# A four-layer graph network: two node stages between and behind edge loops, reordered

**Profiler page.** One profiled execution on the slowest core, in us unless ns is written; L12 is line 12 of the kernel. 1 busy time (PEld: TensorE's weight loads), 2 busy tenths in 40 slices (PEclk: granted clock), 3 DMA queues, 4 the chain that ended last, 5 costly groups with the idle time before them and its releaser, 6 DMA issues.

```text
span 4360.9 us, 64519 instructions
## 1 busy us (share of the span) xinstructions
PE 2809.7 (64%) x19184; PEld 2226.4 (51%) x19184; DVE 1762.3 (40%) x4651; ACT 893.8 (20%) x1063; POOL 2538.1 (58%) x2590
## 2 busy tenths in 40 slices
PE   3688888888766667667667668999953333333334
PEld 2566666666645666666666543444443333333333
DVE  6444444444456666666666550000032222222223
ACT  2222222222234233333333240000031111111111
POOL 2677777777735666766666620000057777777774
PEclk7888888888877777777777769999975555555556
DMA  2444444444327988888898937667423333333333
GB/s 78 122 105 105 111 105 106 105 109 105 97 73 144 208 214 218 223 208 215 221 209 215 212 104 244 224 203 231 149 76 102 101 102 102 106 101 102 101 102 95
DMA packets 713905, 627.24 MB, mean 144 GB/s; under 512 B 437441, under 2 KB 632548, under 8 KB 706050
## 3 DMA queue, kind: packets, MB, share of 16 engines
q1 hardware_dynamic: 598706, 443.78, 38.4%
q0 software_dynamic: 79968, 163.93, 14.9%
q10 hardware_dynamic: 35184, 18.96, 1.5%
HBM read 406.23 MB, written 123.87 MB: 122 GB/s over the span
## 4 chain that ended last, share of the span: by engine, by line
PE 22%; POOL 16%; DMA 14%; issue 11%; DVE 4%; ACT 1%; POOLq 0%; DVEq 0%; ACTq 0%; PEldq 0%
POOL GA L652 16%; DMA GA<-table,idx 13%; PE PS L1715 11%; PE PS L1478 4%; PE PS L1624 4%; DVE POOLED L1392 2%; PE PS L1744 1%; PE PS L1443 1%; PE PS L1463 0%; DVE POOLED L1269 0%; DMA parts<-POOLED 0%; PE PS L1457 0%; PE PS L1444 0%; DVE POOLED L1331 0%; ACT POOLED L888 0%
## 5 line engine op out<-in xcount | busy, mean ns | idle before, releaser
L652 POOL DMA_INDIRECT GA<-table,idx x1666 | 1587.6, 953 | 646.0 <-issue 602.6
L1478 PE MATMUL PS<-OH,POOLED 128*128 128x64 f32 x3332 | 588.8, 350 | 705.4 <-ACT POOLED L952 704.9
L652 POOL DMA_INDIRECT GA<-src_table,idx x833 | 791.6, 950 | 291.2 <-issue 260.8
L1478 PEld LDWEIGHTS PS<-OH,POOLED 128*128 128x128 f32 x3332 | 562.9, 263 | 728.0 <-ACT POOLED L952 712.4
L862 ACT ACTIVATE H<-PS 128x1344 f16<-128x1344 f32 x357 | 362.2, 1040 | 777.6 <-PE PS L1624 776.7
L1624 PE MATMUL PS<-POOLED,HLO 128*128 128x154 f16 (+5 forms) x5831 | 497.5, 255 | 35.8 <-ACT H L862 27.9
L1478 PE MATMUL PS<-OH,GA 128*128 128x64 f32 x1666 | 295.3, 350 | 338.6 <-DMA GA<-table,idx 337.3
L642 POOL TENSOR_TENSOR ln_root<-ln_var,neg_half 128x7 f32<-128x7 f32 x35 | 57.0, 1629 | 749.3 <-DVE ln_var L986 749.1
L1715 PE MATMUL PS<-POOLED 128*128 128x512 f16 (+1 forms) x2340 | 480.0, 369 | 10.5 <-DMA POOLED<-parts 10.5
L1624 PEld LDWEIGHTS PS<-POOLED,HLO 128*128 128x128 f16 x5831 | 461.2, 116 | 46.2 <-ACT H L862 36.2
L1478 PEld LDWEIGHTS PS<-OH,GA 128*128 128x128 f32 x1666 | 280.5, 262 | 352.5 <-issue 330.5
(11 more groups left out here) (201 smaller groups left out, 2842.4 us busy)
## 6 DMA issues: line engine op xcount, KB each, us to landing
edge_counts<-HT SPq DMA_DIRECT2D x60, 1568.0 KB
POOLED<-edge_counts SPq DMA_DIRECT2D x60, 896.0 KB, 4.5
POOLED<-edge_counts SPq DMA_DIRECT2D x60, 672.0 KB, 3.9
POOLED<-in_edge_attr SPq DMA_DIRECT2D x119, 256.0 KB
GA<-table,idx POOLq DMA_INDIRECT x1666
POOLED<-in_dst_rows SPq DMA_DIRECT2D x118, 224.0 KB, 3.7
POOLED<-in_edge_attr_t SPq DMA_DIRECT2D x118, 224.0 KB
POOLED<-in_edge_attr SPq DMA_DIRECT2D x118, 192.0 KB
```

The source lines that it names most:

```text
L652: pool.indirect_dma_start(out=GA[b][:, g, :], out_offset=None, in_=table, in_offset=bass.IndirectOffsetOnAxis(ap=idx[b][:, g:g + 1], axis= ...
L1478: last = mm(agg, rows[:, g, :], OH[b][:, g, :], start=(g == 0), stop=(g == TG - 1))
```

**Starting point.**

| What | Value |
|---|---|
| Profiled execution | 4362.67 us, span 4360.9 us |
| TensorE busy | 2809.7 us (64%) |
| VectorE busy | 1762.3 us (40%) |
| ScalarE busy | 893.8 us (20%) |
| GpSimd busy | 2538.1 us (58%) |
| Gathers from a table (L652), 1666 of them | 1587.6 us, 953 ns each |
| First node stage | 1213.9 to 1336.5 us |
| From the end of the last gather | 4295.3 to 4360.9 us |

**Reference program.**

```python
# layer 0: edge messages through three products, mean by destination, node update, layer norm
agg = segment_sum(msgs, dst) / (count + 1e-08)
u = gelu(concatenate([h, agg], -1) @ uW1 + ub1)
y = u @ uW2 + ub2 + h
x = x + (y - mean(y)) / sqrt(var(y) + 1e-05) * gamma + beta
# layer 1 then reads table1 = relu(layernorm(x)), scaled by 1/sqrt(degree)
...
# layer 3
msg = silu(h[src] + edge_attr)
h4 = h + segment_sum(msg, dst) / maximum(cnt, 1.0)[:, None]
x = x + h + silu(h4 @ W1 + b1) @ W2 + b2
```

**Modification.** The two sweeps behind layer 0 become one, with longer lags; the table for layer 1 has two staging buffers, and its turned copy uses other PSUM banks. The counts are inverted ahead of the last edge group instead of behind it. In layer 3, the node steps of chunk k are put between groups of the edge loop once no later group can add into that chunk; to make sure of it, each group's window position is raised to at least a floor (`least_low`). The last chunk's steps follow the loop. The bias of layer 3's second product moves from GpSimd to a product with a row of ones on TensorE. The general path (edges outside their window; a test on all engines) moves ahead of the loop.

```diff
+LAG_TURN1 = 7
+SLACK_NODES = 42
+CHUNK_GROUP = [-(-((k + 1) * CN + SLACK_NODES) * E // (N * GE)) for k in range(NCH - 1)]
+CHUNK_PAIR = [-(-g // 2) - 1 for g in CHUNK_GROUP]
+LAG_IN, LAG_HIDDEN, LAG_ACT, LAG_OUT = 1, 2, 3, 4
+CHUNK_LAST = [2 * t + 2 for t in CHUNK_PAIR]
...
+        table_stage1 = [table_stage, A3[1]]
...
-        def over_groups(eng, body):
-
-            last = GROUPS // 2 - 1
+        def over_groups(eng, body, *between):
+
+
+            last, first = GROUPS // 2 - 1, 1
             for c in range(2):
                 body(At(c, c, 0, c))
-            with eng.Fori(1, last) as t:
-                for b in range(2):
-                    body(At(2 * t + b, b, t, None))
+            after = sorted((CHUNK_PAIR[k] + lag, k, i) for i, (lag, _) in enumerate(between) for k in range(NCH - 1)
+                           if CHUNK_PAIR[k] + lag < last)
+            for t_after, k, i in after + [(last - 1, None, None)]:
+                if first <= t_after:
+                    with eng.Fori(first, t_after + 1) as t:
+                        for b in range(2):
+                            body(At(2 * t + b, b, t, None))
+                    first = t_after + 1
+                if k is not None:
+                    between[i][1](k, k % 2, lambda n, k=k: k >= n)
             for c in range(2 * last, GROUPS):
                 body(At(c, c % 2, c // 2, c))
+            for lag, stage in between:
+                for k in range(NCH - 1):
+                    if CHUNK_PAIR[k] + lag >= last:
+                        stage(k, k % 2, lambda n, k=k: k >= n)
+            for lag, stage in between:
+                stage(NCH - 1, (NCH - 1) % 2, lambda n: NCH - 1 >= n)
...
 # SyncE
-            sp.wait_ge(acc_done[0], 1)
+            sp.wait_ge(e0["x1_win"], GROUPS)
+            sp.wait_ge(e0["onehot_t"], GROUPS)
...
-            over_chunks(sp, (0, counts1))
...
-                sp.dma_start(node_rows(table1, k), table_stage[:, :, :]).then_inc(n1c["stored"], 16)
-            over_chunks(sp, (0, table1_out))
+                sp.dma_start(node_rows(table1, k), table_stage1[b][:, :, :]).then_inc(tables_stored[b], 16)
+            over_chunks(sp, (0, counts1), (7, table1_out))
...
-            over_chunks(sp, (0, counts4), (4, result))
+            for b in range(2):
+                counts4(b, b, lambda n: False)
+            over_groups(sp, edges3, (LAG_IN + 1, lambda k, b, had: counts4(k + 2, b, had)), (LAG_OUT + 1, result))
...
 # GpSimd
+            for k, (a, z) in enumerate(zip([0] + CHUNK_LAST, CHUNK_LAST + [GROUPS])):
+                pool.memset(least_low[:, a:z], float(k * CN)).then_inc(consts, 1)
...
+            gather_general(x3, table3)
             gather(e3["idx"], table3, e3["msg_in"])
-            gather_general(x3, table3)
-
-
-            def bias4(k, b, had):
-                add_row(k, r_sb2, n4["b_added"])
-            pool.wait_ge(n3["h_added"], NCH)
-            over_chunks(pool, (0, bias4))
...
 # ScalarE
-            over_chunks(act, (0, act1))
...
-            over_chunks(act, (0, apply1), (2, apply_table1), (3, self_loop1))
+            over_chunks(act, (8, self_loop1), (1, act1), (3, apply1), (6, apply_table1))
...
-            over_chunks(act, (0, act4))
+            over_groups(act, edges3, (LAG_ACT, act4))
...
 # VectorE
-            v.tensor_copy(low_row[:, :], LOW_ROW).then_inc(low_copied, 1)
+            v.tensor_tensor(low_row[:, :], LOW_ROW, least_low[:, :], ALU.max).then_inc(low_copied, 1)
...
             def edges0(a):
                 b, c = a.b, a.c
+                if a.known == LAST:
+                    invert_counts()
...
-            over_chunks(dve, (0, agg1), (1, residual1))
-
-
-
-            dve.wait_ge(n1a["y"], NCH)
...
-            over_chunks(dve, (1, scale_shift(n1b)), (0, statistics1), (3, scale_shift(n1c, dinv1)), (2, x1_sum))
+            over_chunks(dve, (0, agg1), (1, residual1), (2, scale_shift(n1b)), (1, statistics1), (5, scale_table1),
+                        (4, x1_sum))
...
             def hh4(k, b, had):
+                if k == NCH - 1:
+                    add_window(e3, GROUPS - 1, True)
+                    dve.wait_ge(e3["added"], GROUPS)
+                else:
+                    dve.wait_ge(e3["added"], CHUNK_LAST[k])
...
-            over_chunks(dve, (0, hh4), (2, x4_sum))
+            over_groups(dve, edges3, (LAG_IN, hh4), (LAG_OUT, x4_sum))
...
 # TensorE
-            over_chunks(pe, (1, update1), (0, messages1), (1, output1))
...
-                turn(4, table_stage).then_inc(n1c["turn"], 1)
-            pe.wait_ge(st["copied"], 1)
-            over_chunks(pe, (0, turn1))
+                turn(2, table_stage1[b]).then_inc(n1c["turn"], 1)
+            over_chunks(pe, (0, messages1), (1, update1), (1, output1), (LAG_TURN1, turn1))
...
-                per_tile(2, t_stage, w_s2[:, :]).then_inc(n4["mm2"], 1)
-            over_chunks(pe, (0, hidden4), (1, output4))
+                bias(2, o_sb2)
+                per_tile(2, t_stage, w_s2[:, :], on_bias=True).then_inc(n4["mm2"], 1)
+            over_groups(pe, edges3, (LAG_HIDDEN, hidden4), (LAG_ACT, output4))
```

More of the change, by code:

```diff
@@ L138, in gnn_kernel @@
         low_row = sb("low_row", [1, GROUPS])
+        least_low = sb("least_low", [1, GROUPS])
         low_all = sb("low_all", [LANES, GROUPS])
@@ L167, in gnn_kernel @@
         c_b1 = sb("c_b1", [F, 2])
-        r_mb2, r_ub2, r_gamma, r_beta, r_gb, r_b2, r_sb2 = (
-            sb(n, [LANES, F]) for n in ("r_mb2", "r_ub2", "r_gamma", "r_beta", "r_gb", "r_b2", "r_sb2"))
-        o_lb = sb("o_lb", [1, F])
+        r_mb2, r_ub2, r_gamma, r_beta, r_gb, r_b2 = (
+            sb(n, [LANES, F]) for n in ("r_mb2", "r_ub2", "r_gamma", "r_beta", "r_gb", "r_b2"))
+        o_lb, o_sb2 = sb("o_lb", [1, F]), sb("o_sb2", [1, F])
         hist = sb("hist", [NT, 5, LANES])
@@ L291, in gnn_kernel @@
         e3 = sems("e3", "idx onehot msg_in msg agg added")
-        acc_done = [sem(f"acc_done{i}") for i in range(4)]
+        acc_done = [sem(f"acc_done{i}") for i in range(3)]
         gathered, attr_in, rows_in, window_in = (slot_sems(n) for n in ("gathered", "attr_in", "rows_in", "window_in"))
@@ L313, in gnn_kernel @@
         n1b = after_norms(1, sems("n1b", "scaled x"))
-        n1c = after_norms(0, sems("n1c", "turn acc stored"), ln_c, 2)
+        n1c = after_norms(0, sems("n1c", "turn acc"), ln_c, 2)
         n2 = after_norms(2, sems("n2", "acc_cp b_added mm v x turn turned mm2 out high r1 mid r2 low stored"))
         n3 = after_norms(3, sems("n3", "mm act mm2 x h_added stored turn2 ht acc_zero"))
-        n4 = sems("n4", "b_added hh1 hh mm act mm2 out stored")
+        n4 = sems("n4", "hh1 hh mm act mm2 out stored")
         def first_weights():
@@ L343, in weights @@
                 yield c_b1[:, h:h + 1], b1[h * F:(h + 1) * F].rearrange("(p a) -> p a", a=1)
-            for row, v in ((r_mb2, mb2), (r_gamma, gamma), (r_gb, gb), (r_b2, b2), (r_sb2, sb2)):
+            for row, v in ((r_mb2, mb2), (r_gamma, gamma), (r_gb, gb), (r_b2, b2)):
                 yield row[:, :], v.rearrange("(a f) -> a f", a=1).to_broadcast([LANES, F])
             yield o_lb[:, :], lin_b.rearrange("(a f) -> a f", a=1)
+            yield o_sb2[:, :], sb2.rearrange("(a f) -> a f", a=1)
         N_FIRST = 16 * len(list(first_weights()))
         N_LOADS = 16 * len(list(weights()))
-        N_CONSTS = 12
+        N_CONSTS = 12 + NCH
         def node_rows(t, k):
@@ L422, in tables_are_stored, with table1_is_stored @@
                 eng.wait_ge(tables_stored[b], 32 * SLOT_CHUNKS[b])
+        def table1_is_stored(eng):
+            for b in range(2):
+                eng.wait_ge(tables_stored[b], 48 * SLOT_CHUNKS[b])
         def general_path(eng, body, steps=None):
@@ L479, in general0 @@
                 load0(c, 0, known, x0.sem, x0.sem)
-            general_path(sp, general0)
+            general_path(sp, general0, x0)
             sp.wait_ge(st["counted"], 1)
@@ L589, in edges3 @@
                 load3(a.c, a.b, a.known, attr_in[a.b])
-            over_groups(sp, edges3)
             def general3(s, c, n, known):
@@ L594, in general3 @@
                 load3(c, 0, known, x3.sem)
-            general_path(sp, general3)
+            general_path(sp, general3, x3)
             def counts4(k, b, had):
-                if had(2):
+                if k >= NCH:
+                    return
+                if k >= 2:
                     sp.wait_ge(n4["hh1"], k - 1)
+                    part_from_waits(sp)
                 sp.dma_start(counts[b][0], stats[2:3, k * CN:(k + 1) * CN].to_broadcast([F, CN])
@@ L699, in _ @@
             over_chunks(pool, (0, inverse_root(n1b)), (1, scaled1), (2, inverse_root(n1c)))
-            pool.wait_ge(n1c["stored"], 16 * NCH)
+            table1_is_stored(pool)
             gather(e1["idx"], table1, e1["agg"])
@@ L844, in apply_table1 @@
             def apply_table1(k, b, had):
[L845 to L848, removed]
+                if had(2):
```

(46 more changed lines are left out.)

**Predicted.** It took two node stages, each alone between long edge stages, to put their length straight into the time. Savings of 30 and 35 us less 7 made 58 us, giving 4305 us, range 4288 to 4326.

**Effect.** The edit saved 1.1% of the run time.

The changed kernel takes 4317.48 us (median of 4 runs, 4315.77 to 4319.73) where the kernel before, on the same chip, takes 4363.71 us: a ratio of 0.9893, with a 95% interval of 0.9875 to 0.991. That is 46.2 us faster. The profiled execution took 4315.77 us with a span of 4314.0 us.

A forecast was written before the change was run, and what follows sets the result against it.

The forecast's parts named there:

- the last node stage: After layer 3's last gather: 65.6 us shrink to some 31 us as six of seven chunks move into the edge stage, 35 saved.
- 14.1 and 2.5: After the last gather: one chunk takes 14.1 us from first product to store, plus about 2.5 us for its bias on TensorE.
- The collision with the bias add: Last node stage: GpSimd's bias add overlaps the last message add, 11.5 us instead of 1.1; removing the bias saves 10.4 us.
- The loss set aside for the edge stage: Layer 3's edge stage: 7 us lost to gathers slowed by VectorE's new work, split loops and the general path's earlier test.
- the size of the one sweep behind layer 0: First node stage: two sweeps of 122.6 us become one of 93 us (68 + 15 + 8 + 2), 30 saved.
- VectorE's 68 us of work: First node stage: VectorE's own work in one sweep, 23.0 + 45.0 = 68 us, the most of any engine.
- 15 us of filling: First node stage: filling a pipeline with lags of up to eight chunks costs perhaps 15 us more.
- 8 us at the end: End of first node stage: VectorE's 13.3 us wait for ScalarE before writing indices becomes about 8 us with two table buffers.
- 2 us more: First node stage: a last 2 us in the sum of 93 us, given without a description.
- The early inversion of the counts: First node stage: counts inverted early spare about 4 us of the wait for their load.

**Why the time fell, and where the prediction missed.**

**The main cause of the 46.2 us is the last node stage.** After the last gather 65.6 us followed before and 26.2 follow now, 39.4 us less. With the first node stage put back and only the last one changed, the kernel took 4324.04 us where the kernel before took 4358.28 us in runs beside it, 34 us less between the medians (29 to 47 by the ratio's interval). Six of seven chunks are done while GpSimd gathers, and those gathers did not get longer: 1068.4 to 1071.8 us in five kernels with the chunks among them, 1068.4 and 1069.9 in two without. About 10.9 of the 39.4 us went with the bias add, as the kernel before without that add has 54.8 us after its last gather. The prediction had 35 us for this stage, with 31 us left after the last gather where 26.2 were measured. The last chunk with its bias took 13.0 us from its division to its last store, where the prediction had 14.1 and 2.5 (the bias alone took 1.8). From that store's issue to the end it took 4.2 us and not 7. The last group took 9.1 us; the prediction's sum left 7.4 for it without a row, and the rows of the kernel before gave 10.6 (from 4295.3 to 4316.30 us, less the 10.4 of the long add).

**The collision with the bias add was as predicted.** The prediction put the last message add's 11.5 us down to GpSimd's bias adds beside it, worth 10.4 us. With the bias left out of the kernel before, the add took 1.09 us and the time fell by 11.3 us (7 to 15). The add reads two operands from SBUF. It began 3.6 us after the seven bias adds did (14.2 us together) and ended 0.95 us after the last of them, so by the trace it did not get in between them. The Trainium skill says in "SBUF — State Buffer", section "SBUF: two separate sides", that VectorE and GpSimd share a port pair as an exclusive lock, and that a VectorE instruction with two SBUF inputs waits for the whole of a GpSimd instruction that reads SBUF and holds the pair. The 11.53 us beside the bias adds and the 1.09 without them agree that it waits; the wait was for the rest of all seven, where one takes 2.03 us.

**The loss set aside for the edge stage was too large.** The prediction took off 7 us for slowed gathers, split loops and the moved test. The gathers took 1.3 us more than before, which is inside the spread of seven kernels (3.4 us), and the stretch ahead of them did not change (1888.9 and 1888.8 us).

**The step that failed is the size of the one sweep behind layer 0.** The prediction gave it 93 us and 30 us of gain, from VectorE's 68 us of work, 15 us of filling, 8 us at the end and 2 us more. Neither the 15 nor the 2 had a row behind it. It also called VectorE the busiest engine; by the same rows TensorE was, with 45.7 + 23.2 = 68.9 us. The sweep took 118.0 us, 4.6 less than the two sweeps. The end was right (8.2 us). Two of the other terms were too small:

- VectorE's work did not stay at 68 us. It was busy 77.5 us, because its copy of the inverse root, 0.17 us by itself, took 1.7 to 2.04 us beside GpSimd's multiplication by gamma; the seven copies took 12.0 us together and 3.0 in the two sweeps. They met in six of seven chunks, and in the two sweeps once. In four of the six GpSimd makes two roots in a row and goes on to the multiplication at the moment VectorE is released; in the other two the multiplication came from behind ScalarE shortly before the copy. With the multiplication cut to one column every copy took 0.16 or 0.17 us and the stage 102.5 us.
- Filling and running out cost 32.2 us of idle VectorE and not 17. TensorE's new order, messages, update, output, leaves it waiting 1.1 us for ScalarE's activation in every chunk, so the first chunks came every 7.4 us and, at a granted clock of 0.60, the second one 10.1 us after the first. With the update ahead of the messages they came every 6.07 us, and the stage took 108.7 us. By the program's waits the single buffer for the averaged messages lengthens the filling too, as a chunk may not write there until TensorE has read the one before; that was not tried alone, and no run shows its share.

With both undone the stage took 97.0 us, 21.0 less, and the kernel 4301.3 us, where the kernel before took 4362.79 us in runs beside it. About 2.9 of the 21.0 us are the clock at the start of the stage, so the two losses are some 18 of the 25 us that the prediction was short. The filling stayed larger than predicted even then: VectorE was idle 24.8 us of the stage besides its wait at the end, and not 17.

**The early inversion of the counts was worth about half of what was predicted.** VectorE's first step of the stage came 7.6 us after the last window before and 5.5 us after it now, 2.1 us and not 4. It no longer waits for the counts' load, as it did in the kernel before, but for TensorE:

```profile
1221.47 1.15 DVE L1230 SCALAR_TENSOR_TENSOR POOLED<-POOLED,c_mb,PS 128x896 f32<-128x896 f32 x1 [7.35 <-DMA POOLED<-stats]
```

That the time, 4317.48 us, lies in the predicted range of 4288 to 4326 us is partly luck, because the misses cancel in part. The prediction had some 25 us too much gain for the first stage, 4.4 too little for the last and 5.7 too much set aside; and the profiled run came to the first stage 4.2 us earlier, which is spread between runs. The miss of the first stage alone would have put the time at 4330 us, outside the range.

**What to carry to other kernels.**

Work that an in-order chain leaves for the end can be done under a stage that another engine paces; six chunks of division, two products and additions went under the gathers and left their length within 2 us. Each step had its own lag, and in the trace the steps on VectorE and ScalarE and the bias product on TensorE waited for no other engine in those six chunks. When two sweeps are joined, sum the busy time of each engine, but then look at which instructions come to lie beside each other: a multiplication on GpSimd that had met one of VectorE's seven copies now met six, and made them ten to twelve times as long. Keep the step that hides an activation between the products on either side of it: moving it cost 1.4 us in each of the first chunks.

**What the runs showed of the hardware.**

- A VectorE copy of 128x7 numbers, 0.17 us, was held for the rest of a GpSimd multiplication of 2.07 us beside it, and again took 0.17 us when that multiplication was cut to 128x7 numbers.
- A VectorE add of two SBUF operands waited through the rest of seven GpSimd additions in a row (14.2 us together) and not through one: 11.5 us in place of 1.1.
- The granted clock at the start of the same node stage differed from run to run of nearly the same program: 0.60 in one, 0.97 in two others, from the first to the second chunk. In all three it was 0.50 (1.2 GHz) in the 5.5 us before, in which TensorE began on the first chunk's products. Between the two with the same order of products the difference was 2.9 us (10.1 against 7.3 us).
